# The loads of the edge attributes move from the SyncE queue to ScalarE, behind the copies that free their buffer

### Which function is being tuned?

```python
edge_index = jnp.stack([src, dst])
h = jnp.maximum(_layernorm(x, axis=-1), 0.0)
x = x + _L0_gnn_ref(h, W1, b1, W2, b2, edge_index)      # two GCN convolutions
h = jnp.maximum(_layernorm(x, axis=-1), 0.0)
x = x + _L1_gnn_ref(h, edge_index, edge_weight, edge_attr_64, ...)

# inside _L1_gnn_ref
C = 0.5 * (jnp.cos(edge_weight * (jnp.pi / CUTOFF_UPPER)) + 1.0)
h = jax.nn.silu(edge_attr @ mlp_w1 + mlp_b1)
W = (h @ mlp_w2 + mlp_b2) * C[:, None]
xf = x @ lin1_w
msg = xf[src] * W
agg = segment_sum(msg, dst) / max(count, 1)
out = silu(agg @ lin2_w + lin2_b) @ lin_w + lin_b
```

### Which lines change?

`load_attr` is now issued by ScalarE. The first five loads stay on SyncE, at the slot where the first of them stood. The load of group q+5 follows the two copies of group q in `pack_out(q)`, so its wait for `packed` has already been met by `pack_out`'s own. The data, the number of loads and the buffers are as before.

```diff
--- before.py
+++ after.py
@@ -237,6 +237,7 @@
                 c, n = (c, n + 1) if n + 1 < SLOT_COUNT[c] else (c + 1, 0)
                 PLAN[c].ends[n] = q // SUPER_GROUPS
     place_packs()
+    FIRST_ATTR_SLOT = min(PLAN[1].attrs)
     LOADED = [order for order, tile in enumerate(PLAN[2].tiles) if tile not in LATE_TILES]
     LAST_PACK_SLOT = max(PLAN[2].packs)
 
@@ -784,17 +785,9 @@
             def load_attr(q):
 
                 s = q % EDGE_SLOTS
-                wait(sp, packed, q - EDGE_SLOTS + 1)
-                if q < NG - 1:
-                    sp.dma_start(edge_in[:, s, :, 0:R],
-                                 edge_attr[q * GROUP:(q + 1) * GROUP, :].rearrange("(k p) r -> p k r", p=P)
-                                 ).then_inc(attr_loaded[s], 16)
-                else:
-                    sp.dma_start(edge_in[:, s, 0:LAST_CHUNKS, 0:R],
-                                 edge_attr[q * GROUP:q * GROUP + LAST_CHUNKS * P, :]
-                                 .rearrange("(k p) r -> p k r", p=P)).then_inc(attr_loaded[s], 16)
-                    sp.dma_start(edge_in[0:LAST_EDGES, s, LAST_CHUNKS, 0:R],
-                                 edge_attr[E - LAST_EDGES:E, :]).then_inc(attr_loaded[s], 16)
+                sp.dma_start(edge_in[:, s, :, 0:R],
+                             edge_attr[q * GROUP:(q + 1) * GROUP, :].rearrange("(k p) r -> p k r", p=P)
+                             ).then_inc(attr_loaded[s], 16)
 
             def store_packed(run):
                 sp.wait_ge(packed_out, PACK_PAIRS * SUPER_GROUPS * (run + 1))
@@ -869,8 +862,9 @@
                         for i in range(PARTS):
                             load_tile(LOADED[0], i)
                     for n in range(SLOT_COUNT[c]):
-                        for q in plan.attrs.get(n, []):
-                            load_attr(q)
+                        if c == 1 and n == FIRST_ATTR_SLOT:
+                            for q in range(EDGE_SLOTS):
+                                load_attr(q)
                         if c == 1 and n < PARTS:
                             store_parts(n)
                         for piece in plan.keeps.get(n, []):
@@ -1242,6 +1236,23 @@
                     wait(act, packed_out, q * PACK_PAIRS + pair)
                     nc.scalar.copy(packed_T[:, run % 2, bass.ds(at[2 * pair], PACK_WINDOW)],
                                    ps_pack[0:RF, pair * PACK_WINDOW:(pair + 1) * PACK_WINDOW]).then_inc(packed_out, 1)
+                if q + EDGE_SLOTS < NG:
+                    load_attr(q + EDGE_SLOTS)
+
+            def load_attr(q):
+
+                s = q % EDGE_SLOTS
+                wait(act, packed, q - EDGE_SLOTS + 1)
+                if q < NG - 1:
+                    nc.scalar.dma_start(edge_in[:, s, :, 0:R],
+                                 edge_attr[q * GROUP:(q + 1) * GROUP, :].rearrange("(k p) r -> p k r", p=P)
+                                 ).then_inc(attr_loaded[s], 16)
+                else:
+                    nc.scalar.dma_start(edge_in[:, s, 0:LAST_CHUNKS, 0:R],
+                                 edge_attr[q * GROUP:q * GROUP + LAST_CHUNKS * P, :]
+                                 .rearrange("(k p) r -> p k r", p=P)).then_inc(attr_loaded[s], 16)
+                    nc.scalar.dma_start(edge_in[0:LAST_EDGES, s, LAST_CHUNKS, 0:R],
+                                 edge_attr[E - LAST_EDGES:E, :]).then_inc(attr_loaded[s], 16)
 
             def node_2(j):
                 b = j % SETS
```

### What did one profiled run look like?

The page is one execution under the profiler, slowest core; times in us unless marked ns, Lnnn a source line. Parts: engine busy times, 40 slices in busy tenths (PEclk is TensorE's granted clock), DMA queues, the critical chain, the costliest instruction groups (busy, mean ns, idle before and its releaser), DMA issues.

```text
span 1463.4 us, 36572 instructions
## 1 busy us (share of the span) xinstructions
PE 1256.9 (86%) x12469; PEld 1097.4 (75%) x12470; DVE 918.9 (63%) x3249; ACT 579.8 (40%) x1265; POOL 1027.1 (70%) x1039
## 2 busy tenths in 40 slices
PE   2357988898988988898679999999999499989996
PEld 2145887787887877788579999999999266766774
DVE  3987566677676777687526557656655535655664
ACT  2947564655556656566213413413310021211221
POOL 7667776775776677567477777777677567777773
PEclk9965999999999999999679999999999588989997
DMA  3246667666665665666778878878867624445532
GB/s 98 79 122 171 180 192 206 184 191 193 183 194 166 193 177 169 183 195 202 221 207 234 265 207 245 250 222 248 243 197 213 156 70 112 107 106 119 121 97 61
DMA packets 260338, 255.28 MB, mean 174 GB/s; under 512 B 136211, under 2 KB 217800, under 8 KB 259253
## 3 DMA queue, kind: packets, MB, share of 16 engines
q1 hardware_dynamic: 217269, 165.00, 39.0%
q0 software_dynamic: 42880, 87.88, 21.9%
HBM read 182.45 MB, written 70.31 MB: 173 GB/s over the span
## 4 chain that ended last, share of the span: by engine, by line
PE 54%; POOL 17%; issue 9%; DVE 8%; DMA 5%; ACT 4%; ACTq 2%; SPq 1%; DVEq 0%; POOLq 0%
PE ps_product L2118 28%; POOL ring_parts L1057 17%; PE ps_pack L2092 9%; PE ps_banks L2074 8%; PE ps_banks L2056 3%; ACT adjacency L1207 2%; DMA ring_parts<-node_table,packed_src 2%; ACTq L1237 1%; ACT packed_T L1243 1%; DMA src_raw<-in_src_dram 1%; PE ps_pack L2100 1%; PE ps_banks L2052 1%; DVE code_onehot L1598 1%; DMA edge_in<-in_edge_attr_dram 1%; DVE z_nodes L1421 1%
## 5 line engine op out<-in xcount | busy, mean ns | idle before, releaser
L2118 PE MATMUL ps_product<-adjacency,table_parts 128*128 128x232 bf16 x4704 | 531.3, 265 | 0.2 <-ACT adjacency L1207 0.2
L1057 POOL DMA_INDIRECT ring_parts<-node_table_parts,src_idx x384 | 390.8, 1018 | 172.7 <-issue 118.3
L1057 POOL DMA_INDIRECT ring_parts<-node_table,src_idx x384 | 378.5, 986 | 147.8 <-issue 114.1
L2118 PEld LDWEIGHTS ps_product<-adjacency,table_parts 128*128 128x128 bf16 x4704 | 460.1, 99 | 8.7 <-issue 0.3
L1207 ACT CAST adjacency<-ps_banks 128x550 f32 x504 | 336.9, 668 | 304.8 <-PE ps_banks L2074 258.2
L1057 POOL DMA_INDIRECT ring_parts<-node_table,packed_src x216 | 205.5, 952 | 80.8 <-issue 63.7
L2074 PE MATMUL ps_banks<-code_onehot,lo_onehot 128*128 128x400 bf16 (+2 forms) x1494 | 234.0, 268 | 28.0 <-ACT adjacency L1207 24.7
L2092 PE MATMUL ps_pack<-pack_onehot,edge_in 128*67 128x96 f32 x1664 | 183.1, 256 | 46.6 <-ACT packed_T L1243 37.8
L1598 DVE TENSOR_SCALAR code_onehot<-code_iota,code_T 128x600 bf16<-128x600 bf16 x504 | 180.6, 389 | 60.0 <-PE ps_banks L2074 58.0
L2074 PEld LDWEIGHTS ps_banks<-code_onehot,lo_onehot 128*128 128x128 bf16 x1494 | 152.5, 116 | 68.7 <-issue 28.2
L2092 PEld LDWEIGHTS ps_pack<-pack_onehot,edge_in 128*67 128x67 f32 x1664 | 155.8, 146 | 56.7 <-issue 53.6
(11 more groups left out here) (282 smaller groups left out, 1354.4 us busy)
## 6 DMA issues: line engine op xcount, KB each, us to landing
kept_tiles<-adjacency SPq DMA_DIRECT2D x98, 406.0 KB
adjacency<-kept_tiles SPq DMA_DIRECT2D x98, 406.0 KB
edge_in<-in_edge_attr_dram SPq DMA_DIRECT2D x207, 128.0 KB
packed_attr<-packed_T SPq DMA_DIRECT2D x8, 864.0 KB, 6.5
adjacency<-packed_attr SPq DMA_DIRECT2D x6, 1152.0 KB, 9.3
ring_parts<-node_table,src_idx POOLq DMA_INDIRECT x384
ring_parts<-node_table_parts,src_idx POOLq DMA_INDIRECT x384
node_table_parts<-table_parts SPq DMA_DIRECT2D x7, 672.0 KB, 3.7
```

What stands on the lines that cost most here:

```text
L1057: gps.indirect_dma_start(to, None, rows, bass.IndirectOffsetOnAxis(index, 0)).then_inc(gathered[s], 16)
L2118: product = mm(ps_product[:, 0:COLS], table_parts[:, k, part, :], adjacency[:, buffer_of(c, tile), k, :], start=(k == 0 and part == 0), st ...
```

### How fast was the old version?

| what | value |
| --- | --- |
| time of the profiled execution | 1465.17 us |
| its span | 1463.4 us |
| PE busy | 1256.9 us (86%) |
| ACT busy | 579.8 us (40%) |
| POOL busy | 1027.1 us (70%) |
| DVE busy | 918.9 us (63%) |
| PE / ACT busy from 400 to 500 us (pass 1) | 88.68 / 58.60 us |
| PE / ACT busy from 900 to 1000 us (pass 2) | 100.00 / 30.64 us |
| copies at line 1243 that start from 100 to 715 us | 268, two a group |
| SyncE's queue at line 789 waiting for the packing of line 2092 | 393.8 us, 145 times |
| that queue from 736.57 us on, ten issues of line 789 | 32.58 us with their gaps |

### Did it help?

The kernel now needs 1.2% more time.

The kernel after takes 1486.45 us (median of 10 runs, 1481.97 to 1488.45), the one before 1466.64 us over 10 runs: a ratio of 1.0125, 95% interval 1.0103 to 1.0148. The profiled execution has a span of 1483.5 us, against 1463.4 us.

The account below looks back on a forecast made before the run. The prediction took TensorE to set the pace where the change acts. From 1470.4 us it added 10 us for ScalarE's issues and took off 3 us for earlier loads: 1477 us, range 1457 to 1497.

Parts of the forecast that it names:

- What bounds the kernel: Where the change acts: TensorE sets the pace, eight or nine tenths busy in pass 1, nearly nine in pass 2.
- The gain: Mainly at the start of pass 2: attribute loads no longer queue behind SyncE's tile loads, 2 to 4 us off.
- a fifth of 51 us of issue time: Pass 1: about 134 issues take 51 us of ScalarE's queue; a fifth reaches TensorE, +10 us.
- The reason given for the fifth: Pass 1: an issue delays the next chunk copy, which TensorE needs only two chunks later.
- The price of one issue: ScalarE's queue, each of 203 groups: one added issue of about 0.384 us.
- The strongest opposite: Pass 1 and change of passes: without SyncE's head-of-line waiting, some 20 us shorter, about 1450 us; faster by over 1%: 0.13.
- the slow end: ScalarE's issues stretch toward 3.9 us, or half of the 51 us is exposed: near 1496 us; slower by over 1%: 0.30.

### Why the time lay inside the range, and which step was too small

- **The main cause is ScalarE's time for issuing, where ScalarE sets TensorE's pace.** The kernel went from 1466.64 to 1486.45 us. With the loads left on SyncE and a 64-byte transfer issued on ScalarE behind each group's packed copies, it took 1490.76 us, against 1468.64 us without. Issues on ScalarE alone bring a loss as large as that of the change.
- **How near it was.** A loss of 7 us was forecast (10 added, 3 taken off), and 19.8 us were measured. The time of 1477 us came nearer than that, 9 us below the measured one, as it was added to 1470.4 us, the median of three runs, where ten gave 1466.64 us. The range was 20 us wide to each side, and slower by over 1%, which came, had a chance of 0.30, against 0.57 for within 1%.
- **What bounds the kernel** was said to be TensorE, and for most of it that held: in pass 2, where TensorE is full, the issues are all but free (360.3 us before, 361.9 us after for the same work). Nearly all of the loss is in pass 1, 18.1 us. There it did not hold where tiles change: TensorE has only counts to do and waits for ScalarE's copies.
- **The gain** was put at 2 to 4 us, from loads that no longer stand behind the tile loads on SyncE. The change of passes became 2.0 us shorter, and TensorE's wait for loads fell from 4.4 to 0.8 us. Right in kind and size.
- **The failed step is what the issues cost TensorE in pass 1.** The prediction let a fifth of 51 us of issue time, 10 us, reach TensorE, all of it as waiting, and put nothing for the clock. It was 18.1 us: TensorE was idle 6.5 us more, and busy 11.6 us more with the same matmuls. So the waiting alone was below the 10 us; the term that was missing is the lower clock that follows the waiting.
- **The place was wrong too.** The reason given for the fifth was that a chunk copy is needed only two chunks later, and it was applied to all issues alike. Where TensorE has products to do between two counts there was no loss at all (303.5 us became 302.8 us). Where the tiles change, ScalarE's copies follow each other with pauses of 0.17 to 0.18 us and the slack of two chunks is used up; these slots and the two behind each went from 248.5 to 266.9 us. Moving only the 48 loads at those places and at the ends of pass 1 cost 11.4 us, moving the other 155 cost 4.7 us with an interval that holds zero.
- **The price of one issue was right.** It was put at 0.384 us; an issue took ScalarE 0.374 us and, where a chunk copy follows directly, put it back by 0.39 us in the median. ScalarE was less free than its busy share says, though: reads of positions into its queue's registers are not counted as busy, and with the instructions of its queue it was occupied for some 395 of 552.0 us in the kernel before, where 323.1 us were busy. In one slot at a change of tiles the issue pushed back such a read of 1.35 us, and with it a copy that TensorE was waiting for.
- **The clock was not in the sum.** In pass 1 the lower clock of 1.2 GHz ruled for 51 us instead of 27 us. In one slot where TensorE executed 1.14 and 0.46 us in 4 us, the clock then stood at 0.50 of full for about 7 us, past the end of the sparse work. Unused products put into the slots at which tiles change took the low stretches from 12 to 3 in the kernel after, and the distance to the kernel before with the same products was 10.2 us, with wide intervals. So the clock makes a part of TensorE's added busy time; how much of the kernel's loss it makes is not settled. The Trainium skill, "TensorE: Matmul & The Clock Gate", Terms, gives the penalty of a gated clock as the gated time times the share of pulses left out. By that rule 24 us more at half rate would cost 12 us, an estimate, and TensorE's added busy time agrees, with 11.6 us.
- **The strongest opposite, that a freed SyncE shortens pass 1 by 20 us,** did not come. Its 393.8 us of waiting for the packing vanished from its queue, but it then waited 285.4 us for the chunk copies at its tile stores, where it had been 55.4 us, and 197.3 us for rows at its row stores, where it had been 38.9 us. The Trainium skill, "DMA: Bandwidth & Descriptors", Issuing engines are not separate DMA queues, says that starting transfers on several engines "will only save the time on the sequencer it takes to initiate the DMA". The runs agree: but for the 2.0 us at the change of passes, what SyncE saved was not needed, and what ScalarE spent was. On the slow end, issues stretching toward 3.9 us did not come either: none of ScalarE's 202 full loads took more than 0.435 us.
- **Open:** with SyncE made to wait for the packing as before, but the loads still on ScalarE, the kernel took 1480.21 us, some 7 us below the kernel after by ratio (1.0079 against 1.0125, measured on different chips, with intervals that just touch). SyncE's order may have a part in the loss. The experiment with the small transfer, in which SyncE was as before, speaks against a large one.

### What carries over to other kernels?

An engine's average idle share doesn't say that an issue on it is free: ask in which stretches that engine sets the pace of the one that bounds the kernel, and count the issues that fall there. Count the register reads of its queue too, which busy time leaves out. Move issues off a queue that waits long only if somebody waits for that queue; here that gave 2.0 us. A few tenths of a microsecond put between two dependent engines can be paid twice, once as waiting and once by TensorE's lower clock behind the gap: here 6.5 us more idle and 11.6 us more busy in pass 1.

### What did the runs show of the hardware that I had not expected?

- Issuing a transfer of 64 bytes took ScalarE 0.435 us, longer than the 0.374 us for a load of 128 KB over 128 partitions.
- An issue between two ScalarE copies delayed the second by 0.39 us in the median of 87 places, about its own length, and by 0.69 us in the slot looked at, where 0.32 us lay behind the copy's register instruction with no wait that the profile shows. Such a lag stood behind 2 of the 87 issues, and ahead of 3 copies in the kernel before.
- ScalarE's reads of chunk positions into registers took 0.30 to 1.64 us each, 92 of them in the 552.0 us looked at, and none of it counts as busy.
- SyncE's issues of the same load had a median of 0.384 us but went up to 3.9 us, with the tile stores and loads in its queue; on ScalarE's own queue none of 202 took more than 0.435 us.
